# Graph attention on one core: another order of the products on TensorE in the loop over groups of edges

**Profile.** One profiled execution on the slowest core, in us unless ns is written; L12 is line 12 of the kernel. 1 busy time (PEld: TensorE's weight loads), 2 busy tenths in 40 slices (PEclk: granted clock), 3 DMA queues, 4 the chain that ended last, 5 costly groups with the idle time before them and its releaser, 6 DMA issues. The chain is left out here.

```text
span 11113.3 us, 205665 instructions
## 1 busy us (share of the span) xinstructions
PE 6824.4 (61%) x45360; PEld 5673.9 (51%) x45360; DVE 5018.9 (45%) x19347; ACT 2777.0 (25%) x5002; POOL 8304.4 (75%) x6569
## 2 busy tenths in 40 slices
PE   1444444444444444444444578888888988889887
PEld 1433433333343433333343456666666766667666
DVE  2333333333333333333333656666666666666665
ACT  1111111111111111111111123333333333333333
POOL 1888888888888888888888467777777777777771
PEclk7666666666666666666666789898988888998997
DMA  9666666666666666666666667777777777777772
GB/s 212 107 105 107 105 105 107 105 105 107 105 105 107 106 106 106 107 105 105 107 105 106 193 195 209 206 204 207 205 205 205 207 202 208 206 205 205 206 208 82
DMA packets 2266460, 1664.97 MB, mean 150 GB/s; under 512 B 763524, under 2 KB 2024262, under 8 KB 2265830
## 3 DMA queue, kind: packets, MB, share of 16 engines
q0 software_dynamic: 628992, 668.10, 35.3%
q1 hardware_dynamic: 1631218, 963.68, 30.3%
q10 hardware_dynamic: 5877, 29.94, 0.7%
HBM read 1376.17 MB, written 284.55 MB: 149 GB/s over the span
## 5 line engine op out<-in xcount | busy, mean ns | idle before, releaser
L499 POOL DMA_INDIRECT rel_sum<-sums,row x3224 | 5005.5, 1553 | 1198.5 <-issue 746.0
L1125 POOL DMA_INDIRECT kv<-kv_rows,src_idx x3232 | 3220.3, 996 | 1191.5 <-issue 951.3
L450 PE MATMUL coef_ps<-same,spread 128*128 128x128 f32 x6448 | 1628.8, 436 | 3550.3 <-DVE spread L418 3027.7
L450 PEld LDWEIGHTS coef_ps<-same,spread 128*128 128x128 f32 x6448 | 1420.2, 325 | 3725.8 <-DVE spread L418 3194.1
L432 DVE TENSOR_TENSOR row<-moved,src_col 128x8 int32<-128x8 f32 x403 | 69.1, 172 | 3780.0 <-DMA rel_sum<-sums,row 3779.9
L418 DVE TENSOR_SCALAR spread<-iota_n,rel_col,w_col 128x128 f32<-128x128 f32 x3224 | 1212.0, 380 | 0.0
L1160 PE MATMUL ring_ps<-pick,q_win 128*128 128x128 f32 x6464 | 1096.0, 321 | 184.7 <-DMA q_win<-q_rows 184.0
L414 DVE SCALAR_TENSOR_TENSOR same<-src_bc,src_col,later 128x128 f32<-128x128 f32 x3224 | 1120.3, 347 | 177.0 <-DVE row L432 166.6
L478 ACT ACTIVATE sums<-sum_ps 128x512 f32<-128x512 f32 x806 | 437.6, 594 | 2900.0 <-DMA rel_sum<-sums,row 2897.9
L1160 PEld LDWEIGHTS ring_ps<-pick,q_win 128*128 128x128 f32 x6464 | 930.9, 222 | 414.2 <-issue 349.0
L1225 PE MATMUL out_ps<-put,kv 128*128 128x128 f32 x6464 | 1054.8, 313 | 138.1 <-ACT acc L1505 128.7
(11 more groups left out here) (171 smaller groups left out, 6507.0 us busy)
## 6 DMA issues: line engine op xcount, KB each, us to landing
q_win<-q_rows SPq DMA_DIRECT2D x3232, 64.0 KB
src_bc<-src_flat SPq DMA_DIRECT2D x403, 512.0 KB, 4.1
x_win<-in_x SPq DMA_DIRECT2D x3224, 64.0 KB
rel<-rel_flat SPq DMA_DIRECT2D x202, 512.0 KB
attr<-in_edge_attr SPq DMA_DIRECT2D x804, 128.0 KB
kv<-kv_rows,src_idx POOLq DMA_INDIRECT x3232
mark<-marks SPq DMA_DIRECT2D x808, 64.0 KB
rel_sum<-sums,row POOLq DMA_INDIRECT x3224, 3.3
```

The lines of the kernel that those rows point to most:

```text
L450: last = nc.tensor.matmul(coef_ps[k][:, i, :], spread[:, b, j, :], same[:, b, j, :], start=True, stop=True)
L499: pool.indirect_dma_start(out=rel_sum[r], out_offset=bass.IndirectOffsetOnAxis(ap=row[:, b, j:j + 1], axis=0), in_=sums[:, b, j, :], in_of ...
L1125: pool.indirect_dma_start(out=kv[:, 2 * i + u, j, :], out_offset=None, in_=kv_rows, in_offset=bass.IndirectOffsetOnAxis(ap=src_idx[:, i, t ...
```

**Old kernel.**

| What | Value |
|---|---|
| Time, median of 3 runs | 11130.42 us (11123.43 to 11138.24) |
| Profiled execution, span | 11113.3 us |
| Busy in the span: TensorE, VectorE, ScalarE, GpSimd | 61%, 45%, 25%, 75% |
| Busy in 8000 to 9000 us (in the attention stage): TensorE, VectorE, ScalarE, GpSimd | 898, 615, 388, 724 us |
| Granted TensorE clock there | 0.89 |
| TensorE's wait for the carry scans (L1326), 7000 to 10500 us | 91.0 us in 159 waits |
| TensorE's wait for the drop values (L1349), the same stretch | 19.3 us in 75 waits |
| GpSimd's wait for output products, the same stretch | 193.0 us in 131 waits |

**Task.**

```python
q = (x @ Wq + bq).reshape(n, H, DH)
k = (x @ Wk + bk).reshape(n, H, DH)
v = (x @ Wv + bv).reshape(n, H, DH)
e = (edge_attr @ We + be).reshape(-1, H, DH)
logits = ((q[dst] * k[src]).sum(-1) + (q[dst] * e).sum(-1)) * SCALE
m = segment_max(logits, dst)
ex = exp(logits - m[dst])
attn = ex / segment_sum(ex, dst)[dst]
out = segment_sum(attn[..., None] * v[src], dst)
return out.reshape(n, D) @ Wo + bo      # then residual and layer norm
```

**Change tried.** TensorE's list alone is reordered; each function stays as it is. `out_bank(c, 1)` and `logits(n, 1)` go ahead of `q_fill(n, 3)`, `attr_fill(m, 0)` ahead of `logits(n, 3)`, `spread_carry(n)` behind `q_fill(m, 0)`, and `spread_drop(n)` behind `out_bank(c, 3)`.

```diff
                     if mid:
                         keys(n, 1)
-                        q_fill(n, 3)
                         logits(n, 1)
                     if old:
                         out_bank(c, 1)
                     if mid:
+                        q_fill(n, 3)
                         logits(n, 2)
-                        logits(n, 3)
                     if new:
                         attr_fill(m, 0)
+                    if mid:
+                        logits(n, 3)
                     if old:
                         out_bank(c, 2)
                     if mid:
                         gather_ends(n)
-                        spread_carry(n)
                     if new:
                         q_fill(m, 0)
                     if mid:
-                        spread_drop(n)
+                        spread_carry(n)
                     if old:
                         out_bank(c, 3)
+                    if mid:
+                        spread_drop(n)
                     if new:
                         q_fill(m, 1)
```

**Predicted.** The prediction took TensorE to pace the attention stage's loop. +1.2 us x 202 = +242 us, less 60 us for shrinking query window waits, gave about +190 us: 11,320 us, range 11,190 to 11,440 us.

**After the run.** Run time stayed within half a per cent, up by 0.38%.

The kernel after the change takes 11181.24 us (median of 4 runs, 11163.54 to 11185.74) against 11131.15 us before: a ratio of 1.0038, interval 1.0026 to 1.0049, or 50 us slower. The prediction said 11,320 us, within 11,190 to 11,440 us.

A forecast was written before the change was run, and what follows sets the result against it.

The forecast's parts named there:

- TensorE paces the loop: Attention stage: TensorE, about 88% busy with short idle pieces, sets the loop's pace; 202 groups of about 21.9 us each.
- Join of bank 1 behind product 3: VectorE's order: q fill 3 1.57 us later delays product 3, the join, its copy and bank 2, +1.2 us a group.
- Carry behind q fill 0, bound by the pick: TensorE's order: q fill 0 can't start sooner, carry product comes 1.1 us or more later, eating the gain; worth nothing.
- Waits for query windows shrink: TensorE's waits, 146.7 us in 160 groups, shrink as the loop lengthens: 0.3 us a group back, -60 us.
- The rival, the clock: New spacing keeps TensorE's clock up, some 1.5 us a group back, about 11,060 us; faster by over 0.2%: chance 0.13.

**Why the prediction was wrong, with the right sign.**

The forecast was 11,320 us, or +190 us, within 11,190 to 11,440 us; the measured change is +50 us, from 11131.15 to 11181.24 us. That the kernel got slower, as forecast, is in part luck: it got slower by a way that the prediction did not have.

**The step that failed: "TensorE paces the loop".** It was argued from TensorE's busy share ("about 88%"; the trace has 89%, 3123.87 of 3500 us), from short idle pieces and from GpSimd waiting for it. The kernel is paced by SyncE, whose list of DMA issues takes 20.6 us a group plus 1.0 us for the turn of its loop, out of 21.9 us, and which before had waited for TensorE only 5.3 us in the whole stage. Three runs show it. One more small load in that list, about 0.45 us a group with TensorE's order untouched, made the kernel 104 us slower (11230.67 us). With the five mark loads taken off that list the kernel took 11093.16 us, TensorE's waits for query windows vanished and SyncE began to wait, 961 us. And with the carry and drop products alone moved, TensorE's median group fell from 21.1 to 19.7 us while the kernel took the same time (11126.24 us, ratio 1.0003). The views of the prediction did not hold SyncE's queue: it isn't among the busy shares of the page. The trace had shown its mark all the same: TensorE's wait for query windows, 146.7 us, was taken for a nuisance that shrinks. It was TensorE waiting for the engine that sets the pace.

The Trainium skill says, in "DMA: Bandwidth & Descriptors", section "Issuing engines are not separate DMA queues", that starting DMAs from several engines only saves the time on the sequencer to initiate them, "which is usually small relative to the DMA itself". Here that time, with the gaps between the issues, is the pace of the loop: 20.6 us of each group of 21.9 us. The kernel with one more small load, 104 us slower, shows that it counts, and the measurement decides.

**The main cause of the 50 us.** TensorE's order now holds SyncE up where it used not to: SyncE waits 40.3 us instead of 5.3 us, nearly all of it ahead of the load of the second half of the query windows, which must wait until q fill 3 has read the previous ones. Before, q fill 3 had ended 3.95 us (median) when SyncE came to that load, and SyncE came first in 1 of 199 groups; after, the margin is 2.23 us and SyncE comes first in 31. TensorE's own time of a group (its period without waits for DMA) passed SyncE's 21.9 us in 37 groups of 186 by 17 us in sum before, and in 57 groups by 64 us after. That sum doesn't foretell the loss by itself: with the carry and drop products alone moved it was 47 us in 60 groups, SyncE came first in 6 groups, and no time was lost. In an ordinary group TensorE's own time went from 19.5 to 20.6 us, still under 21.9 us; the groups with a half-speed stretch lay under 23 us before and reach 24.5 to 25 us after. The waits come with those: of the 31 groups in which SyncE came first, 28 had over 5 us at half speed between the start of q fill 0 and the end of q fill 3, of the other 168 only 26. Before, 89 of 198 groups had as much and SyncE lost nothing in them, so half speed does it only together with the later q fill 3. The last 13 of the 48 us of span are not accounted for by these waits. Most of it falls behind SyncE's loads: from the start of its last group of loads to the end the kernel took 285.4 us, before 270.6 us; why is not shown.

**Join of bank 1 behind product 3: right, and 1.1 us.** That q fill 3 would come 1.57 us later and drag VectorE's product 3, the join of bank 1, its copy and bank 2 along, 1.2 us a group, was foreseen. The trace shows the join directly behind product 3, 0.59 us of wait ahead of logits 3 and 0.85 us ahead of bank 2, and a group 1.1 us longer. Its multiplication by 202, to 242 us, was the error. With q fill 3 alone moved, an ordinary group took 20.8 us instead of 19.5 us, 1.3 us more, and the kernel lost 16 us (11141.05 us).

**Carry behind q fill 0, bound by the pick: the wait right, its value wrong for TensorE.** The prediction held that q fill 0 can't start before its mask (the pick) is made, so that this part is worth nothing. q fill 0 does wait for its pick, 105.9 us in 3500 us. "Worth nothing" holds for the time. TensorE itself gained: with this part alone the shortest common group was about 19.3 us instead of 19.5 us, and fewer groups had over 5 us at half speed (65 instead of 86 of 186).

**Waits for query windows shrink: right, 38.8 us in 3500 us,** 0.2 us a group where 0.3 us was taken. They are what is left of SyncE's time once TensorE has spent its own: with the carry and drop products alone moved, where TensorE spent less, they grew from 146.7 to 234.8 us.

**The rival, the clock:** the prediction named a rise of TensorE's clock as the strongest way to a faster kernel. The granted clock did rise, from 0.90 to 0.94, and TensorE's busy time fell by 84 us in 3500 us, 0.5 us a group where 1.5 us was named. It made the kernel no faster, since TensorE had slack. Nor do the rows bear out that a bank takes 2.05 us "behind the idle pieces" and 1.16 us elsewhere: in the same rows the bank at 9018.13 us stands behind 0.53 us of idle time and took 1.16 us.

What stays open is why the parts don't add up. The three together cost 50 us; without q fill 3's move the other two cost 145 us (11271.7 us), with over 5 us at half speed in 109 of 180 groups. Against the kernel with the carry and drop products alone moved, which lost nothing, that one has only the attribute transposes moved besides. The stretches looked at follow idle time (1.27 and 1.85 us in those shown), and the order changes how often they come; the runs don't show what sets that. An extra buffer for the query windows, which would free SyncE of the wait with its list unchanged, was not tried.

**What to carry to other kernels.**

Before pricing a reorder on the busiest compute engine, look at the queue that issues its loads: add up issue times and gaps over a turn of the loop and ask whether that engine ever waits. If it doesn't, it sets the pace and idle time on the others is slack. In this kernel a reorder that made TensorE's median group 1.4 us shorter gained nothing, and others lost by holding back the buffers that the issuing engine refills. A wait for a load on a busy engine can be the mark of it: here it took up gains and losses alike.

**What the runs showed of the hardware that was not expected.**

- The turn of SyncE's loop over three groups cost about 3.2 us each time, where the same place in the other two groups took 0.26 and 0.34 us: 1.0 us a group on the pacing engine. Most of it follows the branch. With 319 instructions of SyncE a turn the median gap behind the branch was 2.65 us; with the five mark loads moved to ScalarE the turn had 272 instructions and that gap was 0.22 us. Nothing was run between these two lengths.
- TensorE's clock falls and rises again inside one group. After 1.85 us of idle time ahead of q fill 0 the changed kernel ran at a granted clock of 0.50 (1.2 GHz) from 9014 to 9022 us, with no idle time in that stretch, against 1.00 (2.4 GHz) from 9024 to 9036 us:

```profile
9014.00:9022.00 8.00, 8.00 (x37) 6.67 (x36) 3.93 (x11) 2.55 (x7) 5.24 (x6) 0.50 0.54 141
9024.00:9036.00 12.00, 10.21 (x100) 7.24 (x98) 7.52 (x18) 3.57 (x5) 5.53 (x6) 1.00 0.77 217
```

- The order of the same products alone moved the stage's granted clock between 0.86 and 0.95, and the kernel's time did not follow it: with q fill 3 alone moved it was 0.95 and the kernel 16 us slower than before, which ran at 0.90.
